# Weight scales through TensorE instead of GpSimd, q and k biases at the eviction, and constant products in the opening waits

## The edit

The largest magnitude over partitions comes from a TensorE transpose and a VectorE maximum; a second small product spreads the four powers of two to all partitions. Each matrix has its own load semaphore, and the maxima are taken apart from the scales. The biases of q and k in the first attention are loaded as columns through ScalarE's queue and added where ScalarE empties PSUM, in three parts of 128 columns (k's eviction has the same form as q's below); their bias products are gone. The first weight set is split in the order k, q, v, and TensorE begins k after the first third. Maxima and scales move in VectorE's order, and `stay_awake` puts 164 products of a constant table with itself into TensorE's opening. The bias rows of the three directed sets are split in one instruction each instead of three.

```diff
-        gall = sb("gall", [P, 4])
-        pow2 = sb("pow2", [P, 4])
+        ones_of_4 = sb("ones_in_4_rows", [4, P])
...
-                self.loaded = sem(f"weights_loaded_{self.n_prepared}")
+                self.loaded = [sem(f"weights_loaded_{self.n_prepared}_{k}") for k in range(len(matrices))]
...
-            def find_scales(self, dve):
-                n = len(self.groups)
+            def find_max(self, dve):
                 self.link(dve, dve.memset(amax[:, :, :], 0.0))
-                dve.wait_ge(self.loaded, self.all_loaded)
-                for g, (ms, bs) in enumerate(self.groups):
-                    for m, k in enumerate(ms):
-                        last = dve.tensor_reduce(amax[:, g, m:m + 1], self.raw[k], AX.XY, ALU.max, apply_absolute_value=True)
-                dve.wait_ge(self.vectors_loaded, self.all_vectors)
+                for k in sorted(self.group_of):
+                    dve.wait_ge(self.loaded[k], 16)
+                    g = self.group_of[k]
+                    m = self.groups[g][0].index(k)
+                    last = dve.tensor_reduce(amax[:, g, m:m + 1], self.raw[k], AX.XY, ALU.max, apply_absolute_value=True)
+                wait(dve, self.vectors_loaded, self.all_vectors)
                 for g, (ms, bs) in enumerate(self.groups):
                     if bs:
                         last = dve.tensor_reduce(amax[:, g, len(ms):len(ms) + 1], self.raw_bias[:, bs[0]:bs[-1] + 1], AX.XY,
                                                  ALU.max, apply_absolute_value=True)
                 self.link(dve, last)
                 dve.tensor_reduce(gmax[:, :], amax[:, :, :], AX.X, ALU.max).then_inc(w_reduced, 1)
-                dve.wait_ge(w_all_max, self.n_prepared + 1)
-
-                self.link(dve, dve.tensor_scalar(pow2[:, :].bitcast(I32), gall[:, :].bitcast(I32), EXPONENT, None,
+
+            def turn_max(self, pe):
+                wait(pe, w_scaled, self.n_prepared)
+                wait(pe, w_lo_ready, self.n_split if self.transposed else 0)
+                pe.wait_ge(w_reduced, self.n_prepared + 1)
+                pe.transpose(banks[0][0:4, 0:P], gmax[:, :], ident[:, :]).then_inc(w_max_turned, 1)
+
+            def spread_power(self, pe):
+                pe.wait_ge(w_power, self.n_prepared + 1)
+                pe.matmul(banks[1][:, 0:4], ones_of_4[:, :], powers[:, :], start=True, stop=True).then_inc(w_power_spread, 1)
+
+            def find_scales(self, dve):
+                n = len(self.groups)
+                mine = slice(self.column, self.column + n)
+                dve.wait_ge(w_max_turned, self.n_prepared + 1)
+                self.link(dve, dve.tensor_reduce(power[:, :], banks[0][0:4, 0:P], AX.X, ALU.max))
+                self.link(dve, dve.tensor_scalar(power[:, :].bitcast(I32), power[:, :].bitcast(I32), EXPONENT, None,
                                                  ALU.bitwise_and))
-                self.link(dve, dve.tensor_scalar(pow2[:, :], pow2[:, :], 2.0 ** -60, None, ALU.max))
-                mine = slice(self.column, self.column + n)
-                self.link(dve, dve.reciprocal(scale[:, mine], pow2[:, 0:n]))
+                self.link(dve, dve.tensor_scalar(power[:, :], power[:, :], 2.0 ** -60, None, ALU.max))
+                dve.tensor_scalar(powers[:, :], ident[0:4, 0:4], power[:, 0:1], None, ALU.mult).then_inc(w_power, 1)
+                dve.wait_ge(w_power_spread, self.n_prepared + 1)
+                self.link(dve, dve.reciprocal(scale[:, mine], banks[1][:, 0:n]))
                 dve.tensor_scalar(scale[:, mine], scale[:, mine], TOP, None, ALU.mult)
-                dve.tensor_scalar(unscale[:, mine], pow2[:, 0:n], 1.0 / TOP, None, ALU.mult).then_inc(w_scaled, 1)
+                dve.tensor_scalar(unscale[:, mine], banks[1][:, 0:n], 1.0 / TOP, None, ALU.mult).then_inc(w_scaled, 1)
                 dve.wait_ge(w_scaled, self.n_prepared + 1)
-
-            def find_largest_of_all(self, pool):
-
-                pool.wait_ge(w_reduced, self.n_prepared + 1)
-                pool.partition_all_reduce(gall[:, :], gmax[:, :], P, bass.bass_isa.ReduceOp.max).then_inc(w_all_max, 1)
...
-        W0 = Weights(names("L0", "Wq", "Wk", "Wv"), names("L0", "bq", "bk"), [([0], [0]), ([1], [1]), ([2], [])], False,
-                     0, 0, [raw[:, n] for n in (0, 1, 2)], 0, 2, 1)
+        W0 = Weights(names("L0", "Wq", "Wk", "Wv"), [], [([0], []), ([1], []), ([2], [])], False,
+                     0, 0, [raw[:, n] for n in (0, 1, 2)], 0, 0, 2, in_order=(1, 0, 2))
...
+                    if is_last(t):
+                        act.activation(qT[:, :], q_bank[:, 0:D], ACT.Copy, scale=q_unscale[:, 1:2]).then_inc(q_ready, 1)
+                        return
+                    for c in range(C):
+                        part = act.activation(qT[:, c128(c)], q_bank[:, c128(c)], ACT.Identity, bias=q_bias[:, c:c + 1],
+                                              scale=q_unscale[:, 0:1])
+                    part.then_inc(q_ready, 1)
...
-                W0.bias_rows_high(act, bias_rows, [(0, 0, 0), (1, 1, 1)])
                 W0.split_high(act)
                 act.wait_ge(setup, 2)
-                W0.ready(act)
                 k_evict(first[0])
...
+                W0.find_max(dve)
                 W0.find_scales(dve)
...
-                W1.find_scales(dve)
+                W1.find_max(dve)
                 biased_max(first[0], 0)
                 biased_max(first[0], 1)
                 biased_max(first[0], 2)
-                W2.find_scales(dve)
+                W1.find_scales(dve)
                 att_stats(first[1])
                 att_mean_var(first[1])
                 v_lo_split(first[0])
+                W2.find_max(dve)
...
-                W2_upper.find_scales(dve)
+                W2_upper.find_max(dve)
                 left_lo(single[0])
                 biased_max(first[1], 0)
                 biased_max(first[1], 1)
                 part_sides(single[0])
                 diagonal(single[0])
                 biased_max(first[1], 2)
-                W3.find_scales(dve)
-                dve.tensor_scalar(q_unscale[:, 1:2], unscale[:, COLUMN["last"]:COLUMN["last"] + 1], -float(D ** -0.5), None,
-                                  ALU.mult).then_inc(setup, 1)
...
+                W2_upper.find_scales(dve)
+                W2_upper.bias_rows_low(dve, ROW["upper"])
                 W2_upper.split_low(dve)
                 att_stats(first[2])
                 att_mean_var(first[2])
                 v_lo_split(first[1])
                 att_var_eps(first[2])
                 add_to_x(single[0])
+                W3.find_max(dve)
+                W3.find_scales(dve)
+                dve.tensor_scalar(q_unscale[:, 1:2], unscale[:, COLUMN["last"]:COLUMN["last"] + 1], -float(D ** -0.5), None,
+                                  ALU.mult).then_inc(setup, 1)
...
-                        if not is_last(t):
-                            pe.matmul(bank[:, c128(m)], bias_rows[:, w, c128(m)], first_and_33rd[:, :], start=True, stop=False)
                         for c in range(C):
                             mm = three_products(pe, bank[:, c128(m)],
                                                 (weights.w_hi[:, w, c, c128(m)], weights.w_lo[:, w, c, c128(m)]),
-                                                hTs(t, c), first=c == 0 and is_last(t), last=c == C - 1)
+                                                hTs(t, c), first=c == 0, last=c == C - 1)
...
+                def stay_awake(pe, bank, products):
+                    for _ in range(products):
+                        pe.matmul(banks[bank][:, 0:P], first_and_33rd[:, :], first_and_33rd[:, :], start=True, stop=True)
...
                 att_turn_h(first[0])
+                stay_awake(pe, 2, 80)
+                W0.turn_max(pe)
+                W0.spread_power(pe)
+                stay_awake(pe, 2, 16)
+                pe.wait_ge(w_lo_ready, 3)
+                project_k(first[0])
+                pe.wait_ge(w_lo_ready, 6)
+                project_q(first[0])
+                stay_awake(pe, 2, 12)
+                score(first[0])
+                stay_awake(pe, 2, 24)
+                W1.turn_max(pe)
+                W1.spread_power(pe)
                 pe.wait_ge(setup, 2)
                 W0.ready(pe)
-                project_k(first[0])
-                project_q(first[0])
-                score(first[0])
                 project_v(first[0])
+                stay_awake(pe, 2, 24)
                 W1.turn(pe)
                 attend(first[0], 0)
                 attend(first[0], 1)
                 attend(first[0], 2)
+                W2.turn_max(pe)
+                W2.spread_power(pe)
...
+                pe.wait_ge(w_lo_ready, W2.all_split)
+                stay_awake(pe, 2, 8)
...
+                W2_upper.turn_max(pe)
+                W2_upper.spread_power(pe)
                 W2_upper.turn(pe)
                 turn_v_bias(pe)
+                W3.turn_max(pe)
+                W3.spread_power(pe)
```

(91 more changed lines are left out.)

17 lines of the change are left out of this document (6 added, 11 removed).

## The computation

```python
h = relu(layernorm(x))
q = split_heads(h @ Wq + bq)          # first attention, 12 heads of 32
k = split_heads(h @ Wk + bk)
v = split_heads(h @ Wv + bv)
scores = q @ k.T / sqrt(32) + beta * adj         # masked where adj == 0
x = x + softmax(scores) @ v
...
x = x + directed(relu(layernorm(x)), W_left, W_self, W_right, ...)      # single
x = x + directed(directed(relu(layernorm(x)), 0), 1)                    # lower, upper
x = x + attention(relu(layernorm(x)), Wq, Wk, Wv, Wo, encoding_bias=adj)  # last
```

## Baseline

| What | Value |
|---|---|
| Measured time, median of three runs | 2495.95 us (2493.44 to 2498.7) |
| The profiled execution: its own time, its span | 2495.49 us, 2493.4 us |
| Busy over the span: TensorE, VectorE, ScalarE, GpSimd | 94%, 79%, 71%, 66% |
| Chain that ended last, by engine | TensorE 84%, GpSimd 3%, issue 3%, DMA 2%, VectorE 1% |
| TensorE busy in 400 to 1400 us | 995.77 of 1000 us, granted clock 1.00 |
| VectorE, ScalarE, GpSimd busy in 400 to 1400 us | 824.92, 754.27, 706.34 us |
| TensorE busy in 25:50, 50:75, 75:100 us | 10.86, 9.20, 17.87 us, clock 0.80, 0.57, 0.81 |
| TensorE busy in 100:125, 125:150, 150:175, 175:200 us | 4.42, 16.33, 24.27, 22.20 us, clock 0.60, 0.70, 0.95, 0.93 |
| VectorE busy in 0:25, 25:50, 50:75, 75:100 us | 8.85, 19.06, 13.72, 17.56 us |

### One profiled run, no edit

One profiled execution on the slowest core, in us unless ns is written; L12 is line 12 of the kernel. 1 busy time (PEld: TensorE's weight loads), 2 busy tenths in 40 slices (PEclk: granted clock), 3 DMA queues, 4 the chain that ended last, 5 costly groups with the idle time before them and its releaser, 6 DMA issues.

```text
span 2493.4 us, 80405 instructions
## 1 busy us (share of the span) xinstructions
PE 2355.6 (94%) x26817; PEld 1742.7 (70%) x26817; DVE 1981.7 (79%) x8952; ACT 1778.8 (71%) x4412; POOL 1638.1 (66%) x2197
## 2 busy tenths in 40 slices
PE   2489999999999999999999999999999999999985
PEld 1357777777777777777777777777777777777753
DVE  5567888888888878888878888888888888888773
ACT  3357777777777777777777777777777777777763
POOL 1136776777677677767766776777677767767762
PEclk8689999999999999999999999999999999999997
DMA  4312232323333323323233232333233232323321
GB/s 149 102 29 53 62 75 61 65 66 66 68 65 66 61 67 62 72 63 65 66 66 68 62 71 59 68 64 70 64 65 66 66 67 66 67 59 70 59 54 36
DMA packets 479851, 165.39 MB, mean 66 GB/s; under 512 B 413392, under 2 KB 479440, under 8 KB 479440
## 3 DMA queue, kind: packets, MB, share of 16 engines
q1 hardware_dynamic: 479440, 160.25, 29.3%
HBM read 46.92 MB, written 12.58 MB: 24 GB/s over the span
## 4 chain that ended last, share of the span: by engine, by line
PE 84%; POOL 3%; issue 3%; DMA 2%; DVE 1%; ACT 0%; SPq 0%; DVEq 0%; POOLq 0%; ACTq 0%
PE bank L146 21%; PE bank L147 21%; PE bank L148 21%; PE bank L1508 4%; PE bank L1446 4%; PE bank L1495 2%; DMA pT<-p 2%; PE bank L1400 2%; PE bank L1462 1%; PE bank L1464 1%; PE bank L1463 1%; PE bank L1553 1%; PE bank L1550 1%; PE bank L1551 1%; PE bank L1407 1%
## 5 line engine op out<-in xcount | busy, mean ns | idle before, releaser
L147 PE MATMUL bank<-w_lo,dir_hT_hi 128*128 128x384 f16 x1728 | 565.4, 327 | 0.0
L146 PE MATMUL bank<-w_hi,dir_hT_hi 128*128 128x384 f16 x1728 | 565.4, 327 | 0.0
L148 PE MATMUL bank<-w_hi,dir_hT_lo 128*128 128x384 f16 x1728 | 565.1, 327 | 0.0
L617 POOL TENSOR_TENSOR p<-probs,p 128x512 f16<-128x512 f32 x384 | 448.3, 1168 | 145.9 <-ACT p L745 123.3
L738 ACT ACTIVATE probs<-minus_scores,minus_max 128x128 f32<-128x128 f32 x1536 | 488.1, 395 | 73.7 <-DVE minus_max L991 73.7
L146 PE MATMUL bank<-hT_hi,w_hi 128*128 128x128 f16 x2304 | 412.7, 220 | 0.7 <-DVE hT_lo L977 0.7
L147 PE MATMUL bank<-hT_lo,w_hi 128*128 128x128 f16 x2304 | 412.7, 220 | 0.0
L148 PE MATMUL bank<-hT_hi,w_lo 128*128 128x128 f16 x2304 | 412.5, 220 | 0.0
L991 DVE CUSTOM_DVE_ANT_0 minus_scores<-bank,minus_score_bias 128x128 f32<-128x128 f32 x1536 | 343.4, 286 | 16.2 <-issue 13.6
L625 POOL TENSOR_TENSOR raw_weights<-raw_weights,gain_offset 128x384 f32<-128x384 f32 x192 | 192.3, 1002 | 165.8 <-ACT raw_weights L825 165.8
L148 PEld LDWEIGHTS bank<-w_hi,dir_hT_lo 128*128 128x128 f16 x1728 | 169.7, 98 | 112.9 <-issue 1.7
(11 more groups left out here) (170 smaller groups left out, 7297.1 us busy)
## 6 DMA issues: line engine op xcount, KB each, us to landing
x<-in_x SPq DMA_DIRECT2D x64, 192.0 KB, 2.6
dir_adj_tile<-in_adj SPq DMA_DIRECT2D x192, 64.0 KB, 2.2
out<-raw_weights SPq DMA_DIRECT2D x64, 192.0 KB, 2.4
adj_tile<-in_adj SPq DMA_DIRECT2D x128, 64.0 KB, 2.1
pT<-p SPq DMA_TRANSPOSE x384, 2.8
raw_weights<-in_L_gnn_Wq SPq DMA_DIRECT2D x2, 576.0 KB, 5.8
raw_weights<-in_L_gnn_Wk SPq DMA_DIRECT2D x2, 576.0 KB, 7.0
raw_weights<-in_L_gnn_Wv SPq DMA_DIRECT2D x2, 576.0 KB, 8.2
```

The costliest lines, as they stand in the source:

```text
L146: pe.matmul(out, stat[0], move[0], start=first, stop=False)
L147: pe.matmul(out, stat[0], move[1], start=False, stop=False)
L148: return pe.matmul(out, stat[1], move[0], start=False, stop=last)
L617: pool.tensor_tensor(p16[:, c, 1, :, :], probs[:, HC * c:HC * c + HC, :], p16[:, c, 0, :, :], ALU.subtract).then_inc(p_lo[c], 1)
```

## A guess before measuring

TensorE was taken to bound the kernel from 250 us on, busy 995.77 of 1000 us, with the opening a chain of latencies. 2496 - 21 (bias products) - 15 (opening, net) = 2460 us, range 2447 to 2474.

## Measured

The kernel now needs 1.7% less time.

| | before | after |
|---|---|---|
| Median | 2496.23 us (2493.44 to 2498.7, 4 runs) | 2453.7 us (2450.51 to 2454.46, 4 runs) |
| Ratio to before | | 0.9828, 95% interval 0.981 to 0.9845 |
| Span of the profiled execution | 2493.4 us | 2452.1 us |
| First store of the output starts | 249.6 us | 227.5 us |
| First to last store | 2241.5 us | 2222.3 us |

The store of each graph's output marks the rounds. The first starts 22.1 us earlier and the 63 distances that follow are 19.2 us shorter together; the rest, from the last store to the end, is 2.3 us in both. 22.1 + 19.2 = 41.3 us, the whole difference of the two spans.

What follows compares the result with a forecast made beforehand.

Steps and rivals of the forecast that it cites:

- The bias products in the rounds: TensorE from 250 us on: removing 384 bias products of q and k at 0.055 us each saves 21 us.
- ScalarE pays off the path: q and k evictions in the rounds: some 0.65 us more ScalarE per round, none of it expected on the path.
- The opening: Up to 200 us, a chain of latencies: earlier first projection, shorter all-reduce waits and constant products, net 15 us gained.
- The first projection: Opening: k after three splits instead of nine and maxima taken as matrices land bring it some 7 us forward.
- the early k: Opening: starting k after three splits instead of nine, a share of the first projection's some 7 us.
- The 17.6 us that VectorE waited for the all-reduces: Opening, five all-reduces: two small products with hand-overs take about 1.5 us where up to 5.8 us was waited.
- The constant products: TensorE's opening: they fill waits and raise the clock from 0.57 to 0.81, worth 1 to 3 us.
- The way to the other side: Longer evictions make TensorE wait 0.7 us per round, constant products delay real ones: about 2510 us; chance of slower 0.03.

## Afterwards

### Why the prediction was right

The prediction was 2460 us with a range of 2447 to 2474; 2453.7 us were measured. The main cause is two gains of like size that do not touch each other. The 384 bias products left the stream of a saturated TensorE, which is worth 19 us between the first and the last store. And the first store came 22.1 us earlier, of which 15.7 us went when the maxima over partitions were taken by GpSimd's all-reduce again and VectorE computed the scales directly behind the maxima again: VectorE no longer stands still for the all-reduces.

**The bias products in the rounds: right.** 21 us were forecast, from 384 products at 0.055 us on an engine busy 995.77 of 1000 us. The distance from the first to the last store fell from 2241.5 to 2222.3 us, 19.2 us. With one such product put back per group of 128 columns, and the biases still added at the evictions, the distance was 2241.0 us and the kernel took 2473.19 us. The forecast counted all 384; 30 of them stand ahead of the first store, and 354 x 0.055 = 19.5 us is what it says of this distance. The Trainium skill, page "TensorE: Matmul & The Clock Gate", section "Wait — 56ns, not 53.3ns?", gives 55.6 ns from start to start for a product of 128 columns at 2.4 GHz. The products put back cost 0.053 us each by the marks and 0.056 us by the ratios, at a granted clock of 1.00, so the trace agrees.

**ScalarE pays off the path: right, its price mis-sized.** 0.65 us more of ScalarE per round was estimated for q's and k's evictions in three parts each. Three parts take 1.16 us in the timeline where one piece took 0.58 us, so the two cost 1.16 us more per round. The parts have a mean of 455 and 469 ns each, not 300, and lie partly over each other. The estimate went down from instructions of 384 and 256 columns; it had too little for what does not shrink with the columns, and nothing for the bias, the second operand with one value per partition. The Trainium skill, page "ScalarE: Activation LUTs", section "What ACT_TABLE_LOAD costs", states 186 ns + 0.833 ns per column and some 93 ns for each operand that is read as one value per partition; an estimate from it is 479 ns for 128 columns with two such operands, and the trace agrees with 455 to 469 ns. With whole evictions and no bias the kernel took 2449.93 us, a ratio to before of 0.9823 against 0.9828: the longer evictions are worth 1 us by the ratios and 3.5 us by the stores, not told apart from nothing. ScalarE had room, at 793 of 1000 us busy.

**The opening: right in direction, mis-sized, and its reasons weighed wrongly.** 15 us were forecast; the first store came 22.1 us earlier.

- The first projection was to come some 7 us forward, by taking maxima as matrices land and by beginning k after three of nine splits. It came 7.6 us forward (30.12 to 22.56 us), but the two halves are worth different things. The maxima were ready 7.3 us earlier (14.0 instead of 21.3 us), and most of that lasts: with the all-reduce and the old order put back, but loads and maxima as changed, the first split still began 6.1 us and the first store 6.4 us earlier than in the kernel before. Of the early k nothing lasts: with k and q held until all nine splits the first projection began 3.2 us later, the first store moved by 0.2 us, and the kernel took 2453.18 us, since VectorE was the pace there.
- The 17.6 us that VectorE waited for the all-reduces were read as a step that two small products would shorten to 1.5 us each. Putting the all-reduce back in the changed kernel cost only 2.9 us (first store 230.4 against 227.5 us, 2457.3 us in all), because the new order gives VectorE other work between maxima and scales. Putting the old order back as well cost 12.8 us more (243.2 us, 2469.47 us in all), and VectorE's wait for the all-reduces rose from 8.1 to 20.9 us. The order of VectorE's work was thus the largest part of the opening's gain in this sequence, and the prediction did not price it; of the last set's maxima it saw only what they give back behind the context, and not that their leaving the place ahead of it was part of the 26.1 us by which this context came earlier. The small products with the old order were not run, so what they would be worth there, where the prediction priced them, stays open.
- What made the waits so long, GpSimd's switch between the all-reduce and its other work, 6.0 to 7.5 us each way, was not seen.
- The constant products were credited with 1 to 3 us through the clock. Without them the kernel took 2447.15 us and the first store came 5.4 us earlier. The granted clock in 25 to 50 us fell from 0.84 to 0.60 and in 50 to 75 us rose from 0.73 to 0.86. The 80 ahead of the first transposition take 6.91 us and held it from 14.0 to 17.6 us. They are a loss within the change: some 4.5 to 5.4 us, as the maxima of that run were ready 0.9 us sooner for another reason.

The credit for the constant products was 6 to 8 us too high, and the early k gave nothing of its share; against them stood an order that was worth 12.8 us and had no term. That these errors went opposite ways is luck, and the sum landed 6 us off. The term for the bias products in the rounds needed no luck.

**The way to the other side** was 0.7 us of waiting per round behind longer evictions, and the constant products in front of real ones, 2510 us in all. Its figures do not add up: 0.7 us in 64 rounds is 45 us, which makes 2505 us on top of the forecast 2460, while "21 us gained turn into 45 lost" would be 2526 us. The waiting did not come. The constant products did stand in front of a real one, and cost some 5 us.

### What to carry to other kernels

Where one engine is saturated, count what each of its small instructions costs from start to start and look for an engine with room that can do the work inside an instruction it already issues: moving a bias into an eviction took 19 us off here and cost between 1 and 3.5 us, not told apart from nothing. In a chain of latencies, see first whether other work can stand between the issue of a slow cross-engine step and the wait for its result: with such an order in place, making the step itself faster brought only 2.9 us more here. Filler products for the clock brought nothing here; compare the time when the awaited operand lands with the time when the filler ends (14.0 and 17.6 us in this case).

### What the runs showed of the hardware that was not expected

- **GpSimd changes slowly between an all-reduce and its other instructions.** In the kernel before and in the two runs with the all-reduce put back, 5.9 to 7.8 us of idle GpSimd stood ahead of the first instruction of the other kind, in both directions, at every change but two where the input came before that time was over, while the all-reduce itself is shown with 0.39 us. Where the wait for the input was longer (10.6 us ahead of 78.56 us in the run with only the all-reduce back), the all-reduce followed at once, so the switch can be hidden. The two exceptions are the very first all-reduces of the two runs with it put back: they started 4.0 and 2.6 us after their input, with 9.5 and 8.5 us of idle GpSimd ahead of it, and why stays open. The Trainium skill, page "GPSIMD Engine Reference", section "2.1 Instruction dispatch", tells of a load of about 6 us at the first call to freshly loaded code with no instruction visible in the profile; the gaps here are alike in size and look, and they stand at each alternation.
- **With its switch hidden the all-reduce is the faster step.** In the kernel before, the first scales began 1.0 us after the maxima were ready (21.34 to 22.31 us), and those of the upper set as well (93.20 to 94.17 us). Through TensorE, with nothing in front of the transposition, they began 2.0 us after (13.12 to 15.14 us, constant products left out).
- **A higher granted clock need not buy time.** 0.84 against 0.60 of full speed in 25 to 50 us went with a first store that was 5.4 us later; VectorE was busy for 21.36 of the 25 us there. In 50 to 75 us the kernel with the constant products had the lower clock, 0.73 against 0.86.
- **The distance from first to last store has a spread of its own.** It was 2218.3 to 2222.3 us in six kernels whose rounds have the same products, the changed one among them, so 4 us in the rounds is not read as an effect.
